# Expert stage as straight code, with SyncE's loads reordered and the last expert sent tile by tile

## The chip, the core and the metric

One core of a Trainium2 chip runs the whole program. The metric is the device time of one execution in microseconds, as the median of several. TensorE (PE) multiplies, VectorE (DVE), ScalarE (ACT) and GpSimd (POOL) do elementwise work, GpSimd also issues the indirect transfers, and SyncE (SP) issues all the plain ones. The engines run side by side and are held together by semaphores.

## The reference, cut to what matters

A transformer block on 8 x 512 tokens of width 128: causal attention with 16 heads, then a mixture of 16 experts with 2 of them for each token. The change is in the second half alone:

```python
slot = flat_e * capacity + pos            # capacity 640 per expert
packed = buf[:E * capacity].reshape(E, capacity, d)          # (16, 640, 128)
h = jax.nn.gelu(jnp.einsum('ecd,edf->ecf', packed, w1) + b1[:, None, :], approximate=False)
expert_out = jnp.einsum('ecf,efd->ecd', h, w2) + b2[:, None, :]
gathered = eflat[jnp.clip(slot, 0, E * capacity - 1)]
out = (gathered * w).reshape(tokens, k, d).sum(axis=1)
```

All of it is float32, with hidden width 512.

## The kernel before, in words

The attention half is straight code, written out for 64 units (8 batches by 8 pairs of heads). Beside it the router places each normed token, and GpSimd scatters the token rows (128 values and a number that tells where the result goes) into `packed` in HBM, 640 rows for each expert. The function `experts` is the second half. Its 16 experts e alternate between two buffers of each kind, `par` = e mod 2: `xe` (the rows, 322.5 KB), `w1` and `w2` (256 KB each), `xeT_hi`/`xeT_lo`, `w1_hi`/`w1_lo`, `hT`, `ye`.

Work on one expert, with the lines of the profile:

- SyncE loads w2 (L1105), w1 (L1100) and the rows (L1096).
- TensorE transposes the five row tiles into `bank_x` (`slots_in`, L1291). VectorE splits them into a high and a low part (`slots_out`, L1178 to L1184; the last step counts `s_xT`). VectorE also splits w1 (`split_w1`, L1190 and L1192, counted by `s_w1s`).
- TensorE multiplies in four chunks (`hidden`, L1306, twelve products for two chunks). ScalarE applies gelu to each chunk (L1273).
- TensorE makes the five output tiles (`outputs`, L1319; two records a product, eight a tile). VectorE adds the bias (`add_bias`, L1230) in two parts, tiles 0 and 1, then 2 to 4, each counted by `s_ye`. GpSimd sends each tile to `results` with one indirect transfer (L1152).

TensorE's order in one turn for expert e is: `hidden(e)` chunks 0 and 1, `outputs(e-1)` tiles 0 and 1, `hidden(e)` chunks 2 and 3, `slots_in(e+1)`, `outputs(e-1)` tiles 2 to 4. The last expert has no `slots_in` behind it: `outputs(14)` is cut in tiles 0 to 2 and tiles 3 and 4, and `outputs(15)` follows.

VectorE's order is `split_w1(e)`, `add_bias(e-2, 0)`, `slots_out(e)`, `add_bias(e-2, 1)`.

SyncE's order in one turn for e is written out in the loop: wait until w1(e) is split and load w1(e+2); wait until the rows of e are split and load the rows of e+2; wait for the second bias part of e and load w2(e+2). Read from one such wait to the next, what follows the second bias part of expert e is w2(e+2), w1(e+3), rows(e+3), in this order, because the other two waits have long been met by then.

All engines run the experts in loops (`Fori`) whose body holds two experts. `settle` is a semaphore increment that follows each wait against a register value. In front of the loops TensorE runs six 128x512 products (L1326) that nobody reads, started by `s_late`, which GpSimd raises when it comes to the last pair of its eight row scatters (L118, L1142).

After the last expert SyncE waits for all transfers to `results`, loads them back in 16 pieces (L1127), VectorE and ScalarE weight them with the gates and add them (L1253, L1258, L1280), and SyncE stores the output (L1130).

Of the kernel before, what the change touches and what calls it, by code (L numbers as in the profile page):

```python
# [8 lines left out]
ALU = mybir.AluOpType  # L9
# [3 lines left out]
P = 128  # L13
B, T, C = 8, 512, 128
H, D = 16, 64
TPB = T // P
# [1009 lines left out]
def experts(nc, x, xn2, scatter_at, routed, w1, w2, b1, b2, ident, s_mark, s_at, s_rows, s_scat, s_routed, s_w1, s_w2, s_b,  # L1026
# [7 lines left out]
    with ExitStack() as ctx:  # L1034
# [51 lines left out]
        s_out = sem("s_out")  # L1086
        s_late = sem("s_late")

        with nc.Block() as block:  # L1089

            @block.sync
            def _(sp):
                def load_slots(e, par):
                    src = packed_view[:, e] if isinstance(e, int) else \
                        packed_view[:, bass.ds(e, 1)].rearrange("p e j c -> p (e j) c")
                    sp.dma_start(xe[:, par, :, :], src).then_inc(s_xe[par], 16)  # L1096

                def load_w1(e, par):
                    src = w1_in[e] if isinstance(e, int) else w1_in[bass.ds(e, 1)].rearrange("e p f -> p (e f)")
                    sp.dma_start(w1[:, par, :], src).then_inc(s_w1[par], 16)  # L1100

                def load_w2(e, par):
                    src = w2_view[:, e] if isinstance(e, int) else \
                        w2_view[:, bass.ds(e, 1)].rearrange("p e c n -> p (e c) n")
                    sp.dma_start(w2[:, par, :, :], src).then_inc(s_w2[par], 16)  # L1105

                sp.wait_ge(s_scat, 16 * TOPK * NT)
                for e in range(2):
                    load_slots(e, e)
                with sp.Fori(0, E // 2 - 1) as k:  # L1110
                    for par in range(2):
                        e = k * 2 + par
                        sp.wait_ge(s_w1s, e + 1)
                        settle(sp, s_mark)
                        load_w1(e + 2, par)
                        sp.wait_ge(s_xT, e + 1)
                        settle(sp, s_mark)
                        load_slots(e + 2, par)
                        sp.wait_ge(s_ye, e * 2 + 3)
                        settle(sp, s_mark)  # L1120
                        load_w2(e + 2, par)

                for par in range(2):
                    sp.wait_ge(s_store[par], 16 * SJ * (E // 2))
                for b in range(B):
                    for k in range(TOPK):
                        sp.dma_start(tiles_of(rows[k], b), results_view[:, k, b]).then_inc(s_back[b], 16)  # L1127
                for b in range(B):
                    sp.wait_ge(s_res, b + 1)
                    sp.dma_start(out_tiles[:, b], tiles_of(rows[0], b)).then_inc(s_out, 16)  # L1130
                sp.wait_ge(s_out, 16 * B)

            @block.gpsimd
            def _(pool):
                g = nc.gpsimd

                pool.wait_ge(s_at, B)
                pool.wait_ge(s_rows, B)
                settle(pool, s_mark)
                for i in range(TPB):  # L1140
                    if i == TPB - 1:
# [4 lines left out]
                def scatter(e, par):  # L1146

                    for j in range(SJ):
                        if j in (0, PART):
                            pool.wait_ge(s_ye, e * 2 + (2 if j == 0 else 3))  # L1150
                            settle(pool, s_mark)
                        g.indirect_dma_start(out=results, out_offset=bass.IndirectOffsetOnAxis(ap=goal[:, par, j:j + 1], axis=0),  # L1152
                                             in_=ye[:, par, j, :], in_offset=None, bounds_check=TOPK * TOKENS - 1,
                                             oob_is_err=False).then_inc(s_store[par], 16)

                with pool.Fori(0, E // 2) as k:
                    for par in range(2):
                        scatter(k * 2 + par, par)

            @block.vector  # L1160
            def _(dve):
                v = nc.vector
                steps = [0]
                dve.sem_inc(s_ye, 1)

                def then(ins):

# [1 line left out]
                    ins.then_inc(s_g, 1)  # L1169
                    dve.wait_ge(s_g, steps[0])  # L1170

                def of_expert(t, e):
                    return t[:, e, :] if isinstance(e, int) else t[:, bass.ds(e, 1), :].rearrange("p a c -> p (a c)")

                def slots_out(e, par):

                    dve.wait_ge(s_xTp, e + 1)
                    v.tensor_copy(of_expert(goals, e), xe[:, par, :, C:ROW].rearrange("p j a -> p (j a)")).then_inc(s_goals, 1)  # L1178
                    v.tensor_copy(xeT_hi[:, par, 0:512], bank_x[:, 0, :])
                    v.tensor_copy(xeT_hi[:, par, 512:CAP], bank_x[:, 1, 0:CAP - 512]).then_inc(s_xhi, 1)  # L1180
                    dve.wait_ge(s_xhi, e + 1)
# [2 lines left out]
                                    in1=xeT_hi[:, par, 512:CAP], op=ALU.subtract).then_inc(s_xT, 1)  # L1184

                def split_w1(e, par):
                    if not isinstance(e, int) or e > 1:
# [31 lines left out]

                def add_bias(e, par, part):  # L1220

                    bias = b2[:, e, :] if isinstance(e, int) else b2[:, bass.ds(e, 1), :].rearrange("p a c -> p (a c)")
                    if part == 0:
                        if not isinstance(e, int) or e > 1:
                            wait(dve, s_store[par], e * (8 * SJ) - 8 * SJ * par)
                        dve.wait_ge(s_goals, e + 1)
                        v.tensor_copy(goal[:, par, :], of_expert(goals, e))
                    lo, n = ((0, PART), (PART, SJ - PART))[part]
                    dve.wait_ge(s_yp, e * 2 + (part + 1))
                    v.tensor_tensor(out=ye[:, par, lo:lo + n, :],  # L1230
                                    in0=bank_y[:, part, 0:n * C].rearrange("p (j c) -> p j c", c=C),
                                    in1=bias[:, None, :].to_broadcast([P, n, C]), op=ALU.add).then_inc(s_ye, 1)

                for e in (2, 3):
# [4 lines left out]
                with dve.Fori(1, E // 2 - 1) as k:  # L1239
                    for e, par in ((k * 2 + 2, 0), (k * 2 + 3, 1)):  # L1240
                        split_w1(e, par)
                        add_bias(e - 2, par, 0)
                        slots_out(e, par)
                        add_bias(e - 2, par, 1)
# [17 lines left out]
            def _(act):  # L1262
# [4 lines left out]
                with act.Fori(0, E // 2) as k:  # L1267
                    for par in range(2):
                        e = k * 2 + par
                        for c in range(FC):  # L1270
                            act.wait_ge(s_hp, e * 4 + (c + 1))
                            settle(act, s_mark)
                            a.activation(hT[:, par, c, :].rearrange("p (h k) -> p h k", h=2), bank_h[:, c % 2, :, 0:HALF],  # L1273
                                         ACT.Gelu, bias=b1[:, bass.ds(e * FC + c, 1)]).then_inc(s_h, 1)

                act.wait_ge(s_gates, 1)
                for b in range(B):
# [6 lines left out]
            def _(pe):  # L1284
# [25 lines left out]
                def outputs(e, par, tiles):  # L1310

                    if 0 in tiles:
                        pe.wait_ge(s_h, e * 4 + 4)
                        pe.wait_ge(s_w2[par], e * 8 + (16 - 8 * par))
                        pe.wait_ge(s_ye, e * 2 + 1)
# [9 lines left out]
                for i in range(6):  # L1325
                    t.matmul(bank_h[:, 1, 1, :], ident[:, :], x[:, 0:TPB, :].rearrange("p a c -> p (a c)"),  # L1326
                             start=True, stop=True)
                slots_in(0, 0)
                hidden(0, 0, (0,))
                slots_in(1, 1)  # L1330
                hidden(0, 0, range(1, FC))

                with pe.Fori(0, E // 2 - 1) as k:
                    for e, par in ((k * 2 + 1, 1), (k * 2 + 2, 0)):
                        hidden(e, par, (0, 1))
                        outputs(e - 1, 1 - par, (0, 1))
                        hidden(e, par, (2, 3))
                        slots_in(e + 1, 1 - par)
                        outputs(e - 1, 1 - par, (2, 3, 4))
# [4 lines left out]
                outputs(E - 1, 1, range(SJ))  # L1344


# [46 lines left out]
```

## Time and profile before

| | |
|---|---|
| median of 3 runs | 1070.25 us (1069.34 to 1071.69) |
| profiled execution, its time | 1071.07 us |
| its span (first to last instruction) | 1069.3 us |
| PE, DVE, ACT, POOL busy | 974.0, 766.4, 692.3, 709.0 us |
| attention and routing | up to some 878 us of the span |
| experts, from the first load of rows to the last transfer to `results` | 878.4 to 1048.1 us |
| reading back, weighting, storing | 1048.1 to 1069.3 us |

A row of the timeline gives start, duration, engine, line, operation and, in brackets, the idle time before it with what ended it. "SPq" is SyncE issuing a transfer; a DMA row in the chain lasts from issue to landing. Durations of matmuls overlap, so a stretch is best read from start to start.

### The profile page before, as it was taken

How to read it: one execution, taken by the hardware profiler on the slowest of the kernel's cores; microseconds unless marked ns; L12 is line 12 of the kernel's file. 1: busy time of each engine (PE TensorE's matmuls, PEld its weight loads, DVE VectorE, ACT ScalarE, POOL GpSimd, SP SyncE). 2: the span in 40 equal slices, each digit the busy share in tenths (PEclk: the TensorE clock that was granted, in tenths of full speed). 3: DMA queues.
4: the chain of work that ended last, by engine and by line, in shares of the span. 5: the costliest groups of instructions: out<-in, count | busy, mean ns of one | idle time of the engine just before them, and what ended most of it. 6: DMA issues, size and time to landing. Idle time of an engine off the chain costs nothing. (4 is left out here: it accounts for less than half of the span.)

```text
span 1069.3 us, 19960 instructions
## 1 busy us (share of the span) xinstructions
PE 974.0 (91%) x6486; PEld 683.8 (64%) x6486; DVE 766.4 (72%) x2235; ACT 692.3 (65%) x1738; POOL 709.0 (66%) x614
## 2 busy tenths in 40 slices
PE   2869999999999999999999999999999958898880
PEld 2546676667666766676666667666765628888880
DVE  4658878887888788879878977888688425344335
ACT  4548868876878588867877886878687304333423
POOL 4757766777778778786887787778677232444461
PEclk9789999999999999999999999999999978999995
DMA  4950000000001001000010010000000112433427
GB/s 150 321 155 21 26 26 16 29 26 29 26 24 36 18 28 34 26 28 24 26 32 23 26 35 29 26 24 26 29 25 25 41 39 61 120 102 113 122 63 246
DMA packets 62234, 60.86 MB, mean 57 GB/s; under 512 B 11143, under 2 KB 46254, under 8 KB 61888
## 3 DMA queue, kind: packets, MB, share of 16 engines
q1 hardware_dynamic: 57536, 52.12, 15.6%
q0 software_dynamic: 4608, 7.62, 2.2%
q8 instruction: 46, 0.75, 0.3%
q14 instruction: 44, 0.36, 0.1%
HBM read 40.26 MB, written 21.31 MB: 58 GB/s over the span
## 5 line engine op out<-in xcount | busy, mean ns | idle before, releaser
L620 DVE CUSTOM_DVE_ANT_0 bank_s<-bank_s,hidden 128x128 f32<-128x128 f32 (+3 forms) x512 | 239.4, 509 | 94.2 <-PE bank_s L880 93.7
L741 ACT ACTIVATE prob<-bank_s,negm 128x128 f32<-128x128 f32 (+3 forms) x512 | 263.3, 523 | 10.1 <-DVE negm L620 10.1
L451 POOL TENSOR_TENSOR swp<-sc,sinw 128x512 f32<-128x512 f32 x128 | 162.1, 1288 | 108.4 <-DVE sc L693 108.4
L880 PE MATMUL bank_s<-qkT 64*128 64x128 f32 (+3 forms) x1024 | 209.0, 485 | 0.0
L430 POOL TENSOR_TENSOR rot<-rot,swp 128x512 f32<-128x512 f32 x128 | 172.1, 1365 | 45.6 <-DVE rot L655 44.2
L921 PE MATMUL bank_t<-ident,prob 128*128 128x128 f32 x1280 | 189.8, 279 | 5.0 <-DVE probT L599 4.0
L444 POOL TENSOR_TENSOR rstd<-ssv,half 128x16 f32<-128x16 f32 x64 | 186.8, 2919 | 5.0
L764 ACT ACTIVATE raw<-bank_m 128x384 f32<-128x384 f32 x248 | 121.4, 490 | 98.5 <-PE bank_m L902 98.4
L921 PEld LDWEIGHTS bank_t<-ident,prob 128*128 128x128 f32 x1280 | 143.1, 141 | 35.8 <-DVE probT L599 20.5
L942 PE MATMUL bank_o<-probT,raw 128*64 128x512 f32 (+3 forms) x1024 | 154.1, 444 | 7.7 <-DVE outT L609 7.2
L1152 POOL DMA_INDIRECT results<-ye,goal x80 | 77.8, 972 | 91.9 <-DVE ye L1230 74.4
L942 PEld LDWEIGHTS bank_o<-probT,raw 128*64 128x64 f32 x1024 | 68.8, 138 | 107.0 <-issue 89.1
L771 ACT ACTIVATE qkT<-bank_m 128x512 f32<-128x512 f32 x128 | 76.9, 601 | 67.3 <-PE bank_m L966 67.1
L880 PEld LDWEIGHTS bank_s<-qkT 64*128 64x128 f32 x1024 | 77.8, 186 | 53.3 <-issue 32.1
L900 PE MATMUL bank_m<-w_hi,xnT_hi 128*128 128x384 f32 x248 | 109.0, 440 | 1.2 <-ACT raw L764 1.2
L599 DVE COPY probT<-bank_t 128x512 f32<-128x512 f32 (+1 forms) x128 | 104.9, 819 | 3.4 <-PE bank_t L921 3.4
L741 ACT ACTIVATION_READ_ACCUMULATOR prob<-bank_s,negm 128x1 f32 x512 | 104.4, 204 | 0.0
L966 PEld LDWEIGHTS bank_m<-ident,rot 128*128 128x128 f32 x512 | 58.2, 143 | 61.3 <-issue 43.4
L966 PE MATMUL bank_m<-ident,rot 128*128 128x128 f32 x512 | 81.4, 282 | 12.0 <-POOL rot L430 10.3
L655 DVE TENSOR_TENSOR rot<-sc,cosw 128x512 f32<-128x512 f32 x128 | 87.1, 720 | 0.0
L782 ACT ACTIVATE probT<-bank_t 128x1024 f32<-128x1024 f32 x64 | 65.6, 1024 | 32.8 <-PE bank_t L921 32.8
L1273 ACT ACTIVATE hT<-bank_h,b 128x640 f32<-128x640 f32 x64 | 50.1, 793 | 56.1 <-PE bank_h L1306 54.1
(130 smaller groups left out, 1601.7 us busy)
## 6 DMA issues: line engine op xcount, KB each, us to landing
invT<-inverse SPq DMA_DIRECT2D x128, 128.0 KB, 2.8
w<-in_w SPq DMA_DIRECT2D x32, 256.0 KB, 3.0
packed<-empty SPq DMA_DIRECT2D x10, 516.0 KB, 5.9
xe<-packed SPq DMA_DIRECT2D x16, 322.5 KB, 4.1
results<-empty SPq DMA_DIRECT2D x8, 512.0 KB, 6.6
inverse<-rinvT SPq DMA_DIRECT2D x256, 1.0 KB
rows<-results SPq DMA_DIRECT2D x16, 256.0 KB, 4.9
x<-in_x SPq DMA_DIRECT2D x8, 256.0 KB, 2.8
```

Of the source, the lines that this page charges most:

```text
L430: g.tensor_tensor(out=rot[:, half_tiles, :], in0=rot[:, half_tiles, :], in1=swp[:, half_tiles, :], op=ALU.add).then_inc(s_rope, 1)
L444: g.tensor_tensor(out=rstd[:, :], in0=ssv[:, :], in1=half[:, 0:1].to_broadcast([P, 16]), op=ALU.pow).then_inc(s_rstd, 1)
L451: last = g.tensor_tensor(out=dst[:, :, :, lo:lo + D // 2], in0=src[:, :, :, hi:hi + D // 2], in1=tab[:, :, None, lo:lo + D // 2].to_broadc ...
L599: v.tensor_copy(probT[:, :, 0:r + 1, r * P:(r + 1) * P], bank_t[:, :, 0:(r + 1) * P].rearrange("p h (j k) -> p h j k", k=P)).then_inc(s_pr ...
L620: v.tensor_tensor_reduce(out=bank_s[:, q % 2, h, 0:(q + 1) * P], in0=bank_s[:, q % 2, h, 0:(q + 1) * P], in1=hidden[:, T - (q + 1) * P:T], ...
L741: return a.activation(prob_tile(h, q), bank_s[:, q % 2, h, 0:(q + 1) * P], ACT.Exp, scale=-1.0, bias=negm[:, q, h:h + 1], accum_out=psums[ ...
L764: a.activation(raw[:, step.slot(2), i, :], projection_bank(n, i, bank_s, bank_m), ACT.Copy).then_inc(s_raw, 1)
L880: last = t.matmul(bank_s[:, q % 2, h, 0:keys], qkT[D * h:D * h + D, par, 0, q * P:keys], qkT[D * h:D * h + D, par, 1, 0:keys], start=True, ...
L900: t.matmul(bank, xnT_hi[:, tokens], w_hi[:, p, :], start=True, stop=False)
L921: last = t.transpose(bank_t[:, h, j * P:(j + 1) * P], prob[:, h, PROB_OFF[r] + j * P:PROB_OFF[r] + (j + 1) * P], ident[:, :])
L942: last = t.matmul(bank_o[D * h:D * h + D, j * P:T], raw[:, step.slot(-1), j, 2 * P + D * h:2 * P + D * h + D], probT[:, h, j, j * P:T], st ...
L966: last = t.transpose(bank_m[:, (2 * a + i) * P:(2 * a + i + 1) * P], rot[:, 2 * w + i, a * P:(a + 1) * P], ident[:, :])
```

## The change

- The loops of all five engines over the experts become straight code. The `settle` increments of these loops go, and so does the first increment of `s_ye`; the waits are on constants.
- SyncE's turn for e is now: wait for w1(e) split, load w1(e+2); wait for the second bias part of e-1, load w2(e+1); wait for the rows of e split, load the rows of e+2. So behind the second bias part of expert e-1 come w2(e+1), rows(e+2), w1(e+3).
- The last expert's five output tiles go to five places in PSUM (`last_bank`), are biased one by one and sent one by one. TensorE's wait for the second bias part of expert 14 moves from tile 0 to tile 2 of expert 15.
- `s_late` is raised before the last row scatter and not before the last two.

```diff
+        def last_bank(j):
+            return (bank_y[:, 0, :], bank_x[:, 0, :], bank_y[:, 1, :], bank_x[:, 1, :], bank_h[:, 0, 0, :])[j]
+        def ye_count(e, part):
+            return 2 * e + part + 1 if e < E - 1 else 2 * (E - 1) + 1 + part
...
-                with sp.Fori(0, E // 2 - 1) as k:
-                    for par in range(2):
-                        e = k * 2 + par
+                for e in range(E - 1):
+                    if e + 2 < E:
                         sp.wait_ge(s_w1s, e + 1)
-                        settle(sp, s_mark)
-                        load_w1(e + 2, par)
+                        load_w1(e + 2, e % 2)
+                    if e > 0:
+                        sp.wait_ge(s_ye, ye_count(e - 1, 1))
+                        load_w2(e + 1, (e + 1) % 2)
+                    if e + 2 < E:
                         sp.wait_ge(s_xT, e + 1)
-                        settle(sp, s_mark)
-                        load_slots(e + 2, par)
-                        sp.wait_ge(s_ye, e * 2 + 3)
-                        settle(sp, s_mark)
-                        load_w2(e + 2, par)
+                        load_slots(e + 2, e % 2)
...
                 for i in range(TPB):
-                    if i == TPB - 1:
-                        pool.sem_inc(s_late, 1)
                     for k in range(TOPK):
+                        if (i, k) == (TPB - 1, TOPK - 1):
+                            pool.sem_inc(s_late, 1)
                         scatter_row(nc, packed, xn2, scatter_at, s_scat, i, k)
...
+                for e in range(E):
                     for j in range(SJ):
-                        if j in (0, PART):
-                            pool.wait_ge(s_ye, e * 2 + (2 if j == 0 else 3))
-                            settle(pool, s_mark)
+                        if e == E - 1:
+                            pool.wait_ge(s_ye, ye_count(e, j))
+                        elif j in (0, PART):
+                            pool.wait_ge(s_ye, ye_count(e, 0 if j == 0 else 1))
...
-                    lo, n = ((0, PART), (PART, SJ - PART))[part]
+                    lo, n = ((0, PART), (PART, SJ - PART))[part] if e < E - 1 else (part, 1)
+                    bank = bank_y[:, part, :] if e < E - 1 else last_bank(part)
...
-                for e in (E - 2, E - 1):
-                    for part in range(2):
-                        add_bias(e, e % 2, part)
+                for part in range(2):
+                    add_bias(E - 2, 0, part)
+                for part in range(SJ):
+                    add_bias(E - 1, 1, part)
...
+                def last_outputs():
+                    pe.wait_ge(s_h, E * FC)
+                    pe.wait_ge(s_w2[1], 16 * (E // 2))
+                    for j in range(SJ):
+                        if j in (0, 2):
+                            pe.wait_ge(s_ye, ye_count(E - 2, j // 2))
+                        for c in range(FC):
+                            last = t.matmul(last_bank(j)[:, 0:C], hT[:, 1, c, j * P:(j + 1) * P], w2[:, 1, c, :],
+                                            start=(c == 0), stop=(c == FC - 1))
+                        last.then_inc(s_yp, 1)
```

## Rows read from the trace of the kernel before

**Rows 1.** Page, part 2: tenths busy of TensorE in 40 slices
```profile
PE   2869999999999999999999999999999958898880
```

**Rows 2.** Waits of PE from 895 to 1040 us: total, times, longest
```profile
PE bank_x L1291 <- DMA xe<-packed: 13.3, 13, 1.3
```

**Rows 3.** Chain that ended last, one turn: start, duration, what
```profile
900.42 0.57 DVE ye L1230
...
901.14 0.37 SPq L1105
...
901.78 0.35 SPq L1100
...
902.38 4.14 DMA xe<-packed
...
906.57 0.77 PE bank_x L1291 x5
...
910.06 0.57 DVE ye L1230
```

**Rows 4.** Timeline of PE: an unstalled turn, and the last one's start
```profile
895.15 0.39 PE L1306 MATMUL bank_h<-xeT_hi,w_hi 128*128 128x320 f32 x1
...
897.00 0.71 PE L1291 MATMUL bank_x<-ident,xe 128*128 128x128 f32 x5
...
900.14 0.39 PE L1306 MATMUL bank_h<-xeT_hi,w_hi 128*128 128x320 f32 x1
...
903.69 0.39 PE L1306 MATMUL bank_h<-xeT_hi,w_hi 128*128 128x320 f32 x1
...
1027.19 0.39 PE L1306 MATMUL bank_h<-xeT_hi,w_hi 128*128 128x320 f32 x1
```

**Rows 5.** Tile xe, 878 to 879 us, the first two loads, issued 0.5 us apart
```profile
DMA to landing us min/median/max: 3.3/3.9/4.4
```

**Rows 6.** DMA view, 884.5 to 890 us: the third load of rows, alone
```profile
q8 instruction: 1, 0.02, 1.4%
...
xe<-packed SPq DMA_DIRECT2D x1, 322.5 KB, 4.2
```

**Rows 7.** Chain, two loads issued back to back by SyncE
```profile
1048.15 0.34 SPq L1127
...
1048.53 0.43 SPq L1127
```

**Rows 8.** Timeline of VectorE: the split of one w1
```profile
915.09 0.46 DVE L1190 CAST w_hi<-w 128x512 fp32r<-128x512 f32 x1 [4.47 <-DMA w<-in_w]
```

**Rows 9.** Groups by line, 840 to 1070 us: ScalarE's table loads
```profile
L1273 ACT ACT_TABLE_LOAD x8 | 10.3, 1283 | 51.8 <-PE bank_h L1306 51.8
```

**Rows 10.** Timeline of VectorE: last bias part of expert 14
```profile
1035.46 0.56 DVE L1230 TENSOR_TENSOR ye<-bank_y,b 128x384 f32<-128x384 f32 x1 [4.02 <-PE bank_y L1319]
```

**Rows 11.** Timeline of POOL: first and last of eight transfers behind it
```profile
1036.87 0.97 POOL L1152 DMA_INDIRECT results<-ye,goal  x1 [1.81 <-DVE ye L1230]
...
1045.81 0.97 POOL L1152 DMA_INDIRECT results<-ye,goal  x1 [0.30 <-issue]
```

**Rows 12.** Timeline of PE: the last expert's outputs
```profile
1036.17 4.70 PE L1319 MATMUL bank_y<-w,hT 128*128 128x128 f32 x40 [0.74 <-DVE ye L1230]
```

**Rows 13.** Timeline of PE: the unread products, and the first transposes
```profile
869.28 8.30 PE L1326 MATMUL bank_h<-x,ident 128*128 128x512 f32 x12 [5.45 <-POOLq L1142]
881.73 1.18 PE L1291 MATMUL bank_x<-ident,xe 128*128 128x128 f32 x5 [4.15 <-DMA xe<-packed]
```

**Rows 14.** Windows: length, PE, PEld, DVE, ACT, POOL busy, clock, DMA, GB/s
```profile
881.75:882.00 0.25, 0.25 (x2) 0.25 (x3) 0.00 (x0) 0.00 (x0) 0.00 (x0) 0.87 1.01 317
```

**Rows 15.** Windows, the same columns: attention, and the experts' loops
```profile
100.00:800.00 700.00, 697.33 (x4634) 462.13 (x4632) 581.93 (x1722) 532.70 (x1405) 532.79 (x432) 1.00 0.09 27
900.00:1030.00 130.00, 116.69 (x922) 113.29 (x921) 51.86 (x132) 50.90 (x61) 64.20 (x66) 1.00 0.38 111
```

**Rows 16.** DMA view, 100 to 800 us: packets of instructions, MB, share
```profile
q8 instruction: 38, 0.62, 0.4%
q14 instruction: 36, 0.29, 0.1%
```

More of the change, by code:

```diff
@@ L1163, in _ @@
                 steps = [0]
-                dve.sem_inc(s_ye, 1)
                 def then(ins):
@@ L1186, in split_w1 @@
                 def split_w1(e, par):
-                    if not isinstance(e, int) or e > 1:
+                    if e > 1:
                         dve.wait_ge(s_hp, e * 4 - 4)
@@ L1220, in add_bias @@
                 def add_bias(e, par, part):
-                    bias = b2[:, e, :] if isinstance(e, int) else b2[:, bass.ds(e, 1), :].rearrange("p a c -> p (a c)")
                     if part == 0:
-                        if not isinstance(e, int) or e > 1:
+                        if e > 1:
                             wait(dve, s_store[par], e * (8 * SJ) - 8 * SJ * par)
                         dve.wait_ge(s_goals, e + 1)
-                        v.tensor_copy(goal[:, par, :], of_expert(goals, e))
-                    lo, n = ((0, PART), (PART, SJ - PART))[part]
+                        v.tensor_copy(goal[:, par, :], goals[:, e, :])
+                    lo, n = ((0, PART), (PART, SJ - PART))[part] if e < E - 1 else (part, 1)
+                    bank = bank_y[:, part, :] if e < E - 1 else last_bank(part)
                     dve.wait_ge(s_yp, e * 2 + (part + 1))
                     v.tensor_tensor(out=ye[:, par, lo:lo + n, :],
-                                    in0=bank_y[:, part, 0:n * C].rearrange("p (j c) -> p j c", c=C),
-                                    in1=bias[:, None, :].to_broadcast([P, n, C]), op=ALU.add).then_inc(s_ye, 1)
-                for e in (2, 3):
+                                    in0=bank[:, 0:n * C].rearrange("p (j c) -> p j c", c=C),
+                                    in1=b2[:, e, None, :].to_broadcast([P, n, C]), op=ALU.add).then_inc(s_ye, 1)
+                for e in range(2, E):
                     split_w1(e, e % 2)
@@ L1266, in _ @@
                 act.wait_ge(s_b, 32)
[L1267 to L1274, printed above, removed]
+                for e in range(E):
+                    for c in range(FC):
+                        act.wait_ge(s_hp, e * 4 + (c + 1))
+                        a.activation(hT[:, e % 2, c, :].rearrange("p (h k) -> p h k", h=2), bank_h[:, c % 2, :, 0:HALF],
+                                     ACT.Gelu, bias=b1[:, e * FC + c:e * FC + c + 1]).then_inc(s_h, 1)
                 act.wait_ge(s_gates, 1)
@@ L1327, in _ @@
                              start=True, stop=True)
+                def last_outputs():
[4 more added lines that the diff above has]
+                            pe.wait_ge(s_ye, ye_count(E - 2, j // 2))
+                        for c in range(FC):
+                            last = t.matmul(last_bank(j)[:, 0:C], hT[:, 1, c, j * P:(j + 1) * P], w2[:, 1, c, :],
+                                            start=(c == 0), stop=(c == FC - 1))
+                        last.then_inc(s_yp, 1)
                 slots_in(0, 0)
@@ L1331, in _ @@
                 hidden(0, 0, range(1, FC))
[L1333 to L1339, printed above, removed]
+                for e in range(1, E - 1):
+                    par = e % 2
+                    hidden(e, par, (0, 1))
+                    outputs(e - 1, 1 - par, (0, 1))
+                    hidden(e, par, (2, 3))
+                    slots_in(e + 1, 1 - par)
+                    outputs(e - 1, 1 - par, (2, 3, 4))
                 hidden(E - 1, 1, (0, 1))
@@ L1343, in _ @@
                 outputs(E - 2, 0, (3, 4))
-                outputs(E - 1, 1, range(SJ))
+                last_outputs()
 def rope_tables():
```

34 lines of the change are left out of this document (9 added, 25 removed).

## The prediction, made before the changed kernel ran

> **What bounds the kernel now.** I read the slices of the page first. TensorE is nine tenths busy almost throughout, and the digits fall only where the experts begin, within them and after them [rows 1]. The diff touches the experts only, so the next view is TensorE's waits there: 13 waits for the rows of an expert, 13.3 us in all, and nothing else worth naming [rows 2]. The chain that ended last shows why those rows are late [rows 3]. It is a ring. The second bias part of expert e-1 ends (900.42 + 0.57 = 900.99); SyncE, which had been waiting for just that, issues w2 at 901.14, w1 at 901.78 and the rows at 902.38; they land 4.14 us later; TensorE transposes them (906.57), makes three output tiles, and the next second bias part ends at 910.63. The reader should see that nothing in this ring needs the bias except w2. The rows wait behind it only because one queue issues all three in order.
>
> How long a turn takes: `hidden` chunks 0 and 1 of expert 2 start at 900.14, those of expert 15 at 1027.19, which is 127.05 us for 13 turns, 9.77 us each [rows 4]. A turn without a stall can be put together from the same rows: 895.15 to 900.14 is its second half (4.99) and 900.14 to 903.69 its first (3.55), so 8.54 us is what TensorE alone needs. 13 x (9.77 - 8.54) = 16.0 us is the most that the reordering can give. It is more than the 13.3 of the waits because matmuls also stop overlapping at each stall.
>
> **The change part by part.** *The loads.* After the bias part come w2, rows, w1 instead of w2, w1, rows. w1(e+2) needs only that w1(e) is split, which happens at the start of the turn before; it goes out behind the rows, and one whole turn is left for it to land. VectorE's split of w1 now starts 4.47 us late, waiting for w1 [rows 8]; this goes, but it freed nobody on the path. The new ring, step by step: first transpose to the end of the second bias part, 910.63 - 906.57 = 4.06 us, and in the unstalled turn 900.99 - 897.00 = 3.99 [rows 3, 4]; I take 4.03. Bias to w2 issue at most 0.15 [rows 3]. w2 issue to rows issue: two loads issued back to back stand 0.38 apart at the start [rows 7], 0.5 for the first two loads of rows [rows 5], I take 0.48. Landing to transpose 0.05 (902.38 + 4.14 to 906.57). The ring is then 4.71 us plus the landing time of the rows; before, 1.39 stood in place of 0.63 between bias and issue of the rows.
>
> The landing time in the new order is not in the trace, so it is bounded. Below by 3.3 us, the first load of rows with nothing ahead of it and others behind; above by 4.4, the second one, with 322.5 KB issued 0.5 us ahead of it [rows 5]. In the new order 256 KB stand 0.48 us ahead. Scaling what the load ahead cost by the size gives 3.3 + 1.1 x 256/322.5 = 4.2; against it stands that with both 256 KB loads ahead, though earlier, it took only 4.14 [rows 3]. I take 4.0 as an estimate. The ring is then 8.71 us, 0.17 over TensorE's 8.54: still the rows, but barely. The gain is 13 x (9.77 - 8.71) = 13.8 us. With 3.3 the ring is shorter than 8.54 and the gain is 16.0; with 4.4 it is 13 x 0.66 = 8.6 us.
>
> *Straight code.* TensorE shows no idle time at the loop's branches; all of its waits are those of rows 2, so it gains nothing of its own there. ScalarE drops seven of eight table loads of 1.28 us, which came while it had nothing to do [rows 9]: nothing. The `settle` increments lie within the 0.15 us from bias to issue. What it adds is code to fetch. The attention part fetched 74 packets of instructions for 12825 instructions of the window's row, 173 a packet [rows 15, 16]; the loops' 2102 instructions would be some 12 packets. TensorE is busy for 697.33 of 700 us in that straight part, so supply does not hold it. But a packet can lie in the way of rows: the third load of rows, alone, took 4.2 us where the first took 3.3, and a packet of instructions came in just then [rows 6]. So up to 0.9 us on a load that meets one. The rows' transfer fills some 3 of 8.7 us, so about 4 of 12 packets meet one; the nearest bounds are 0 and 4 x 0.9 = 3.6, and I take 0.6, since the engine hit is one of sixteen and must be the last.
>
> The Trainium skill (DMA: Bandwidth & Descriptors, "Queues, rings and completion order") says that each DMA engine takes turns between the queue rows it has work for, a packet at a time, so code would indeed share the engines with the rows; that speaks against this part of the change. Rows 6 agree with it so far, with 4.2 against 3.3 us. The other rule (Runtime: NRT & Kernel Launch, "Instruction fetch mechanics") is that a taken branch outside the fetched pages stalls while straight code streams; by it straight code would give TensorE something, where rows 2 leave nothing to give.
>
> *The last expert.* The second bias part of expert 14 ends at 1036.02 [rows 10]. GpSimd then sends its three tiles and the five of expert 15, eight transfers from 1036.87 to 1045.81, 1.277 us apart without a gap [rows 11]. TensorE starts expert 15's outputs at 1036.17 after waiting 0.74, and needs 4.70 us [rows 12]; tile j is ready long before its transfer's turn, already now. Biasing tile by tile takes away the 0.74 on TensorE and brings the first tile earlier, but GpSimd is what ends last. Nothing. If GpSimd were not behind, it would be worth the 0.7 and some of the bias; it is behind by three transfers. The added waits on GpSimd cost nothing while it lags.
>
> *The unread products.* They start one scatter later, about 1.3 us, so at most 1.3 us nearer to the first transposes, before which TensorE sits idle for 4.15 us [rows 13]. The clock falls from 2.4 to 1.2 GHz just after those start [rows 14]. If it falls later, the transposes take 0.71 instead of 1.18 [rows 4, 13], 0.5 us on the path. Bounds: -0.5 (a later rise) and +1.9 (if the clock stays up throughout); I take 0.2.
>
> **Sum.** 13.8 - 0.6 + 0 + 0.2 = 13.4 us. The profiled span of 1069.3 becomes 1055.9, and its time of 1071.07 becomes 1057.7. The median lies 0.8 below that execution, so I predict 1070.25 - 13.4 = 1056.9 us.
>
> **The rivals.** *TensorE becomes the bound outright.* If the rows land in 3.8 us or less, every stall goes and the gain is 16.0, less a little for code: 1054.5 us, or 1052.8 with the clock kept up. For it: no w1 is ahead any more. Against it: the 4.2 of a lone load [rows 6].
>
> *The transfer gives back what the order gained.* If w2 close ahead costs as much as in rows 5, or code comes in between often, the landing is 4.4 to 4.7 us: the gain is 13 x 0.66 = 8.6 down to 13 x 0.36 = 4.7, so 1061.7 to 1065.6 us.
>
> *The order changes nothing*: if what holds the rows back were not SyncE's queue but the split of the rows' buffer, the time would be about 1070. The chain goes through the bias and not through `xeT_lo`, so hardly.
>
> *Slower.* One mechanism: straight code is fetched where a loop was not, and each of some ten more packets stalls TensorE. A transfer takes 3.3 us or more from issue to landing [rows 5]; if that were exposed ten times, 33 us would be lost and the time would be 1070.25 - 13.4 + 33 = 1089.9. It decides from 1.3 us a packet. Against it: 74 packets in attention with TensorE 99.6% busy.
>
> **How the numbers follow.** My forecast, 1055 to 1060: 0.55. TensorE the bound, 1052 to 1055: 0.22. Slow landing, 1060 to 1067: 0.15. No change: 0.03. Slower: 0.05. The range 1052.5 to 1062 takes the first two and the better end of the third. About 0.2% (2.1 us) is what a measurement can tell from no change. Faster 0.92, same 0.03, slower 0.05.
>
> **What would show it.** After: SyncE's rows issued 0.6 us after each second bias part, w1 behind them; TensorE's 13 waits for the rows down from 1.0 to about 0.1 to 0.2 us each; VectorE no longer waiting for w1; eight transfers of GpSimd still 1.28 us apart at the end, ending some 10 us after the last bias part of expert 14. The prediction is wrong if the rows' landing moves out of 3.8 to 4.4, if TensorE shows gaps inside `hidden` or `outputs` (code), or if the end is shorter than now.

## The result and the profile after

The changed kernel takes 1055.27 us (median, 1054.86 to 1056.35) where the kernel before took 1069.8 us beside it (1069.24 to 1071.69): a ratio of 0.9862, with a 95% interval of 0.985 to 0.9874. That is 14.5 us less. The prediction was 1056.9 us, a gain of 13.4. The profiled execution took 1055.64 us with a span of 1053.9, against 1071.07 and 1069.3.

The slices of the page, as in [rows 1]: the row ends in 67999980 where it ended in 58898880.

```profile
PE   2869999999999999999999999999999867999980
```

TensorE's waits between 895 and 1040 us, as in [rows 2], and the landing of the 16 loads of rows (least, median, most):

```profile
PE bank_x L1275 <- DMA xe<-packed: 1.4, 2, 1.1
```

```profile
DMA to landing us min/median/max: 3.0/3.6/5.3
```

Of 13 waits two are left. The ring of [rows 3] is broken up; SyncE's own timeline shows the new order, w2 (L1108), rows (L1102), w1 (L1105):

```profile
900.16 0.37 SPq L1108 DMA_DIRECT2D w<-in_w  x1
900.58 0.51 SPq L1102 DMA_DIRECT2D xe<-packed  x1
901.13 0.52 SPq L1105 DMA_DIRECT2D w<-in_w  x1
```

TensorE's timeline: the start of `hidden` for expert 2, for expert 3, and for expert 15 (as in [rows 4]), and the transposes of one of the two stalled turns:

```profile
899.29 0.39 PE L1290 MATMUL bank_h<-xeT_hi,w_hi 128*128 128x320 f32 x1
...
907.82 0.39 PE L1290 MATMUL bank_h<-xeT_hi,w_hi 128*128 128x320 f32 x1
...
923.02 0.76 PE L1275 MATMUL bank_x<-ident,xe 128*128 128x128 f32 x5 [1.07 <-DMA xe<-packed]
...
1012.18 0.39 PE L1290 MATMUL bank_h<-xeT_hi,w_hi 128*128 128x320 f32 x1
```

A turn is now 907.82 - 899.29 = 8.53 us, TensorE's own 8.54. The 13 turns take 1012.18 - 899.29 = 112.89 us where they took 127.05, a gain of 14.16; 1.87 us above 13 x 8.54 are lost in a few turns. The rest of the 15.4 us between the spans is outside the turns: 0.85 ahead of 899.29 (it was 900.14) and 0.39 behind 1012.18 (1053.9 - 1012.18 = 41.72, it was 1069.3 - 1027.19 = 42.11). In the profiles of the other kernels below, which have the same attention code, the first hidden products start anywhere from 883.2 to 885.7 us, so the 0.85 can't be put down to the change.

One of the two late landings, in the chain that ended last:

```profile
916.68 0.57 DVE ye L1223
...
917.26 0.37 SPq L1108
...
917.67 5.30 DMA xe<-packed
...
923.02 0.76 PE bank_x L1275 x5
```

The rows were issued 0.42 us after the bias part (917.25) and needed 5.30 us, where the median is 3.6. The trace also keeps 16 completion marks for each load (the core has 16 DMA engines): here 15 of them stand within 3.50 us of the issue, and one alone at 5.30. The DMA view of 919.17 to 919.67 us, inside that load, has a packet of code:

```profile
q8 instruction: 1, 0.02, 12.8%
```

The end, as in [rows 10] and [rows 11]: the second bias part of expert 14, and on GpSimd the first and the last of eight transfers behind it.

```profile
1020.45 0.56 DVE L1223 TENSOR_TENSOR ye<-bank_y,b 128x384 f32<-128x384 f32 x1 [4.02 <-PE bank_y L1304]
```

```profile
1021.78 0.97 POOL L1153 DMA_INDIRECT results<-ye,goal  x1 [1.91 <-DVE ye L1223]
...
1030.72 0.97 POOL L1153 DMA_INDIRECT results<-ye,goal  x1 [0.30 <-issue]
```

From the bias part to the last transfer it is 10.27 us, against 10.35 before.

### The profile page after: what moved, and what is told of

It is laid out like the page before. It is cut to its first block and busy times, and to the rows that moved or that the text cites. A ratio compares the mean times of both kernels' runs of the same rounds, so it can differ in the third digit from the quotient of the medians.

```text
span 1053.9 us, 19296 instructions
## 1 busy us (share of the span) xinstructions
PE 971.2 (92%) x6486; PEld 684.4 (65%) x6486; DVE 767.0 (73%) x2238; ACT 684.1 (65%) x1731; POOL 713.2 (68%) x614
## 5 line engine op out<-in xcount | busy, mean ns | idle before, releaser
L118 POOL DMA_INDIRECT packed<-xn,scatter_at x64 | 71.3, 1115 | 23.9 <-issue 23.5
```

## The experiments

Diffs are against the changed kernel unless another is named. Ratios are to the kernel before, run on the same chip.

### straight_old: straight code with the old order of loads

```diff
-                for e in range(E - 1):
...
-                    if e > 0:
-                        sp.wait_ge(s_ye, ye_count(e - 1, 1))
-                        load_w2(e + 1, (e + 1) % 2)
...
+                for e in range(E - 2):
+                    sp.wait_ge(s_w1s, e + 1)
+                    load_w1(e + 2, e % 2)
+                    sp.wait_ge(s_xT, e + 1)
+                    load_slots(e + 2, e % 2)
+                    sp.wait_ge(s_ye, ye_count(e, 1))
+                    load_w2(e + 2, e % 2)
```

> Straight code, but SyncE's order of before: behind each second bias part come w2, w1, rows. Theory (the order gives nearly everything): the rows are again issued after w2 and w1; without the loop's register work the second bias part stands some 1.1 us before the issue and not 1.39, the landing is about 4.1 us, so TensorE waits some 0.7 us for the rows in each of 13 turns; time 1066 us (1064 to 1068), a gain of 4 of the 14.5 us. Rival (the straight code itself is what gives): within 2 us of the changed kernel, 1054 to 1057 us. A second rival, straight code alone gives nothing and code packets cost: 1070 to 1072 us.

Measured: 1069.53 us, ratio 0.9978 (0.9966 to 0.999). TensorE waits 12.5 us for rows in 12 turns. Chain, one turn:

```profile
909.94 0.57 DVE ye L1220
...
910.53 0.37 SPq L1108
...
910.94 0.51 SPq L1105
...
911.49 4.50 DMA xe<-packed
```

The straight code, with the changed end of the last expert, gives 0.1 to 0.34% of the time, about 2 us, so the order gives nearly everything. But my expectation of 1066 was wrong too, and the rows say why. The rows go out 0.98 us after the bias part (911.49 - 910.51) where it was 1.39 in [rows 3], and land after 4.50 instead of 4.14: bias to landing is 5.48 us against 5.53. Over all turns the gain is a little larger: in the kernel before the rows go out 1.39 and 1.75 us after the bias part in turn, with a median of 5.71 us from bias to landing; in the nine turns of straight_old without a packet of 16 KB inside the load the median is 5.49. Issuing them 0.4 to 0.8 us sooner behind the same two loads brought some 0.2. VectorE's second bias parts show the rest:

```profile
929.35 0.56 DVE L1220 TENSOR_TENSOR ye<-bank_y,b 128x384 f32<-128x384 f32 x1 [0.80 <-PE bank_y L1301]
938.93 0.56 DVE L1220 TENSOR_TENSOR ye<-bank_y,b 128x384 f32<-128x384 f32 x1 [0.80 <-PE bank_y L1301]
949.92 0.56 DVE L1220 TENSOR_TENSOR ye<-bank_y,b 128x384 f32<-128x384 f32 x1 [0.80 <-PE bank_y L1301]
```

An ordinary turn is 9.58 us, 0.2 less than the 9.77 of before, but one is 10.99 and a later one 11.05; both hold a load of rows that landed after 5.9 to 6.0 us with a packet of code inside it. So eleven turns add up to 108.2 us, as before (108.1).

### loops_new and loops_again: the loops of before with the new order

Against the kernel before; turns 0, 13 and 14 are written out around the loop in the same order:

```diff
-                with sp.Fori(0, E // 2 - 1) as k:
...
+                with sp.Fori(0, E // 2 - 2) as k:
+                    for e, par in ((k * 2 + 1, 1), (k * 2 + 2, 0)):
+                        sp.wait_ge(s_w1s, e + 1)
+                        settle(sp, s_mark)
+                        load_w1(e + 2, par)
+                        sp.wait_ge(s_ye, e * 2 + 1)
+                        settle(sp, s_mark)
+                        load_w2(e + 1, 1 - par)
+                        sp.wait_ge(s_xT, e + 1)
+                        settle(sp, s_mark)
+                        load_slots(e + 2, par)
```

> Loops of before on every engine, only SyncE's order is new (w2, rows, w1 behind the second bias part). Theory: the rows are issued 0.8 us after the bias part (register work between the two loads), landing 3.5 us, so the ring of 8.4 us is just under TensorE's 8.54: no wait for rows, and no code packets delay a landing, so no landing over 4.1 us; time 1055 us (1053.5 to 1057), the same as the changed kernel within 1.5 us. Rival (straight code carries part of the gain): 1058 to 1063 us, with TensorE waiting 0.3 us or more in most turns.

> The loops of before with SyncE's new order, again, since its first runs ranged from 1056.3 to 1060.1. Theory (loops cost TensorE nothing once the rows are in time): a ratio of 0.986 to 0.987, as the changed kernel. Rival (the loops cost 1.5 us even so): 0.9877 or above again.

Measured: 1058.5 us, ratio 0.9877 (0.9859 to 0.9895), and on another chip 1056.57 us, 0.9881 (0.9866 to 0.9896). Waits of TensorE from 895 to 1040 us in the first one, and landings:

```profile
PE bank_y L1330 <- DVE ye L1241: 0.7, 1, 0.7
PE bank_x L1302 <- DMA xe<-packed: 0.5, 1, 0.5
```

```profile
DMA to landing us min/median/max: 3.3/3.5/4.3
```

The new order alone, with every loop kept, gives 13.2 us (1071.71 - 1058.5) and 12.6 us (1069.13 - 1056.57). The view has landings for half of the 16 loads only, none of these over 4.3 us; the wait of 0.5 us is for one of the others. From 900 to 1030 us two packets of code of 16 KB come in, where the changed kernel has eight. Both ratios lie 0.0015 and more above the changed kernel's, as the rival said, but the intervals overlap with 0.985 to 0.9874, so whether the loops cost 1.5 us is not settled. Where it could come from can be seen. With the loops the rows go out 0.86 us after the bias part and not 0.42, so a load has 0.4 us less before TensorE waits for it. In loops_again TensorE waits 0.9 us for rows in four turns, three of them for landings of 4.0 us with no code near, and its 13 turns take 113.77 us, 2.75 above 13 x 8.54, where the changed kernel has 1.87. In loops_new's trace, which is its fastest execution, they take 112.08.

### rows_first: the rows ahead of the bias wait in SyncE's turn

```diff
                     if e + 2 < E:
                         sp.wait_ge(s_w1s, e + 1)
                         load_w1(e + 2, e % 2)
+                        sp.wait_ge(s_xT, e + 1)
+                        load_slots(e + 2, e % 2)
                     if e > 0:
                         sp.wait_ge(s_ye, ye_count(e - 1, 1))
                         load_w2(e + 1, (e + 1) % 2)
-                    if e + 2 < E:
-                        sp.wait_ge(s_xT, e + 1)
-                        load_slots(e + 2, e % 2)
```

> The changed kernel with the rows taken out from behind the bias wait altogether: per turn w1(e+2), rows(e+2), then the wait for the bias and w2(e+1). Theory (what is left after the change are the landings of 4.5 and 5.3 us): the rows have a whole turn to land, all 13 waits of TensorE for rows are zero, also the 1.07 and 0.31 us; time lower than the changed kernel by 1 to 2.2 us, 1053.3 us. Rival (the rest of the time over TensorE's own is not the rows): no change against 1055.3 us, and idle time of TensorE shows up elsewhere.

Measured: 1053.84 us, ratio 0.9829 (0.9813 to 0.9845). The only wait of TensorE for rows from 878 to 1050 us is the one for the very first load:

```profile
PE bank_x L1274 <- DMA xe<-packed: 4.1, 1, 4.1
```

Every wait in the turns is gone, although the same number of code packets comes in (8 of 16 KB and 5 of 8 KB from 900 to 1030 us in both). So the waits left after the change were late landings and nothing else. But the rows are not free of the bias wait, as SyncE's timeline shows:

```profile
901.09 0.37 SPq L1108 DMA_DIRECT2D w<-in_w  x1
901.51 0.50 SPq L1105 DMA_DIRECT2D w<-in_w  x1
902.06 0.43 SPq L1102 DMA_DIRECT2D xe<-packed  x1
```

They still go out behind w2 and w1, in the order of the kernel before, because the one queue stands at the bias wait of w2. What is new is that they are the rows of e+3 and not of e+2 behind the second bias part of expert e-1: they have a turn more to land, and even a landing of 6.0 us (the last completion mark of the load issued at 902.06) holds nobody up. From the start of the first hidden products to the last bias part of expert 14 it is 134.07 us here and 1020.45 - 884.10 = 136.35 in the changed kernel.

### rows_ahead_w2: rows still behind the bias, but ahead of w2

```diff
                     if e > 0:
                         sp.wait_ge(s_ye, ye_count(e - 1, 1))
-                        load_w2(e + 1, (e + 1) % 2)
                     if e + 2 < E:
                         sp.wait_ge(s_xT, e + 1)
                         load_slots(e + 2, e % 2)
+                    if e > 0:
+                        load_w2(e + 1, (e + 1) % 2)
```

It ran beside the changed kernel once more, on one chip:

> The changed kernel once more, beside the three that follow, on one chip. Expected by every theory: a ratio to the kernel before of 0.986 within 0.0015, which is what the others of this call are read against.

> The rows still wait for the second bias part, but go out ahead of w2: behind the bias part come rows, w2, w1. Theory (a landing is set by what is queued ahead of the rows, not by their own issue time): bias to issue falls from 0.42 to about 0.02 us and the landing from 3.5 to 3.1 us or less where no code comes in; even a landing that meets code, 4.5 us at most, ends in time, so TensorE has no wait or one of under 0.3 us; 1 to 1.5 us faster than the changed kernel of this call. Rival (landing is fixed at 3.5 to 4 whatever is ahead): landing stays 3.5, gain in the landing instant 0.4 us only, and the long landings still leave waits of 0.6 to 0.9 us.

Measured: 1053.33 us, ratio 0.984 (0.9814 to 0.9866); the changed kernel beside it 1056.13 us, 0.9861 (0.9834 to 0.9888). The intervals overlap, but the traces agree with the medians: the 13 turns take 111.32 us against 113.34. The waits for rows are gone but for one, of 0.15 us, in a turn of 8.90; a packet of 16 KB came in 2.1 us after that load's issue, and one of its completion marks is missing from the trace. Landings (of half of the 16 loads), then SyncE:

```profile
DMA to landing us min/median/max: 3.0/3.2/4.4
```

```profile
908.12 0.37 SPq L1102 DMA_DIRECT2D xe<-packed  x1
908.53 0.53 SPq L1108 DMA_DIRECT2D w<-in_w  x1
```

With nothing ahead, and w2 0.41 us behind, a landing takes 3.2 us, with w2 0.42 us ahead 3.5, with w2 and w1 ahead 4.1 (the kernel before) to 4.5 (straight_old). This is the price list that the prediction lacked: w2 costs the rows 0.3 us, w1 another 0.6 to 1.0.

### more_code: 80 semaphore increments more a turn on SyncE

```diff
                         load_w1(e + 2, e % 2)
+                    for i in range(80):
+                        sp.sem_inc(s_mark, 1)
                     if e > 0:
```

> The changed kernel with 80 semaphore increments more per turn on SyncE, between its load of w1 and its wait for the bias, where it is idle: some 1200 instructions more, about 4 or 5 packets of code more between 900 and 1030 us. Theory (packets of code lengthen landings of rows): more landings over 4.1 us than the 2 of the changed kernel, TensorE waits in 3 to 6 turns, 0.5 to 3 us slower than the changed kernel of this call. Rival (the long landings have another cause, bound to the start of the expert stage): the same two or three long landings at the same turns, time the same within 0.5 us.

Measured: 1055.73 us, ratio 0.9859 (0.9834 to 0.9885), the same as the changed kernel beside it. The packets of code from 900 to 1030 us, and TensorE's waits:

```profile
q8 instruction: 8, 0.13, 0.5%
q14 instruction: 12, 0.10, 0.3%
```

```profile
913.21 0.77 PE L1277 MATMUL bank_x<-ident,xe 128*128 128x128 f32 x5 [0.23 <-DMA xe<-packed]
...
923.12 0.77 PE L1277 MATMUL bank_x<-ident,xe 128*128 128x128 f32 x5 [1.17 <-DMA xe<-packed]
...
941.54 0.77 PE L1277 MATMUL bank_x<-ident,xe 128*128 128x128 f32 x5 [1.14 <-DMA xe<-packed]
```

My expectation failed. SyncE's code comes in the small packets of 8 KB (12 instead of 5), and the waits hardly grow. The one of 0.23 us is new against the changed kernel, but last_two_parts, with only five such packets, has it at the same turn (0.22 us), so it can't be put down to the added ones. The two big waits stand at the same two turns as in the changed kernel (0.76 and 1.16 us in its second run), where a packet of 16 KB comes in. The rival's words, the same landings at the same turns, hold, but its reading of another cause doesn't follow: see below.

### last_two_parts: the last expert in two parts again

```diff
-            return 2 * e + part + 1 if e < E - 1 else 2 * (E - 1) + 1 + part
+            return 2 * e + part + 1
...
-                for part in range(SJ):
+                for part in range(2):
                     add_bias(E - 1, 1, part)
...
-                last_outputs()
+                outputs(E - 1, 1, range(SJ))
```

> The changed kernel with the last expert in two parts as before. Theory (GpSimd's eight transfers end last): nothing, 1055.3 us within 0.5; TensorE again waits 0.7 us at the last outputs, and the eight transfers stand 1.28 us apart and end 10.3 us after the second bias part of expert 14. Rival (tile by tile shortens the end): 0.7 us or more slower, 1056.0 to 1057.0 us.

Measured: 1056.88 us, ratio 0.9854 (0.9838 to 0.9871) against the changed kernel's 0.9862 (0.985 to 0.9874): no difference. VectorE's last bias part of expert 14, GpSimd's last transfer, and TensorE's last outputs:

```profile
1022.00 0.56 DVE L1221 TENSOR_TENSOR ye<-bank_y,b 128x384 f32<-128x384 f32 x1 [4.01 <-PE bank_y L1302]
```

```profile
1032.27 0.97 POOL L1151 DMA_INDIRECT results<-ye,goal  x1 [0.31 <-issue]
```

```profile
1022.71 4.70 PE L1302 MATMUL bank_y<-w,hT 128*128 128x128 f32 x40 [0.74 <-DVE ye L1221]
```

10.27 us, to the hundredth what it is tile by tile, with TensorE's 0.74 us back.

### late_back: the unread products started two scatters ahead again

```diff
-                    for k in range(TOPK):
-                        if (i, k) == (TPB - 1, TOPK - 1):
-                            pool.sem_inc(s_late, 1)
+                    if i == TPB - 1:
+                        pool.sem_inc(s_late, 1)
+                    for k in range(TOPK):
```

> The changed kernel with the unread products started before the last two scatters as before. Theory of the prediction: worth 0.2 us, so the time is 0 to 0.5 us above the changed kernel of this call; the idle time of TensorE ahead of the first transposes grows by less than 1.3 us. Rival (the clock is kept for the first experts by the later start): 1 to 1.9 us slower, with the clock up at the first hidden products in the changed kernel and down here.

Measured: 1056.45 us, ratio 0.9872 (0.9846 to 0.9898), beside 0.9861 (0.9834 to 0.9888): nothing that can be told from none. TensorE's idle time ahead of the first transposes is 4.37 us against 3.86. The granted clock is at half through the first hidden products in both. The transposes take 1.33 us here and 1.23 in the changed kernel beside it, but the clock also comes back later there: from the first transposes to the first hidden products of expert 2 it is 18.13 us (881.00 to 899.13) against 18.10 (881.00 to 899.10).

### rows_first_cut and cut_ahead: what the end hangs on

The first is rows_first with expert 14 biased and sent as three tiles and two, the second also makes both groups ahead of the last hidden chunks:

```diff
+        def cut(e):
+            return PART + 1 if e == E - 2 else PART
...
-                    lo, n = ((0, PART), (PART, SJ - PART))[part] if e < E - 1 else (part, 1)
+                    lo, n = ((0, cut(e)), (cut(e), SJ - cut(e)))[part] if e < E - 1 else (part, 1)
...
```

GpSimd's waits and `outputs` use the same cut. In cut_ahead also:

```diff
-                outputs(E - 2, 0, (0, 1, 2))
-                hidden(E - 1, 1, (2, 3))
-                outputs(E - 2, 0, (3, 4))
+                outputs(E - 2, 0, (0, 1, 2, 3, 4))
+                hidden(E - 1, 1, (2, 3))
```

> Rows ahead of the bias wait, and expert 14 biased and sent as three tiles and two (the way TensorE makes them) instead of two and three. If GpSimd's row of transfers is what ends last, as the prediction has it, seven transfers and not eight stand behind the last bias part of expert 14, and that part is 0.14 us shorter: the last transfer starts 8.6 us and not 10.0 after that part begins, some 1.4 us faster than rows_first's ratio of 0.983, so 0.9817. Rival (GpSimd is already behind before that point, or the end hangs on something else): no difference from 0.983.

> As rows_first_cut, and TensorE makes all five output tiles of expert 14 ahead of the last expert's hidden chunks 2 and 3. Theory: GpSimd then sends without a gap from expert 13's second part on, and only 0.2 us more are to be had, although the last bias part of expert 14 comes 1.8 us earlier; TensorE gets an idle time of some 1 us ahead of the last outputs that costs nothing. Rival (the end follows TensorE's bias parts): 1.8 us faster than rows_first_cut, or slower by the idle time.

Measured: 1053.24 us, ratio 0.9842 (0.9828 to 0.9855), and 1052.2 us, 0.9835 (0.982 to 0.985). The times don't tell the cut from rows_first's 0.9829 (0.9813 to 0.9845). The traces do. VectorE's last bias part of expert 14 and GpSimd's last transfer in rows_first:

```profile
1019.46 0.56 DVE L1222 TENSOR_TENSOR ye<-bank_y,b 128x384 f32<-128x384 f32 x1 [4.02 <-PE bank_y L1303]
```

```profile
1029.73 0.97 POOL L1152 DMA_INDIRECT results<-ye,goal  x1 [0.30 <-issue]
```

and in rows_first_cut:

```profile
1019.76 0.42 DVE L1226 TENSOR_TENSOR ye<-bank_y,b 128x256 f32<-128x256 f32 x1 [2.99 <-PE bank_y L1307]
```

```profile
1029.03 0.97 POOL L1156 DMA_INDIRECT results<-ye,goal  x1 [0.30 <-issue]
```

9.27 against 10.27 us. I had expected 1.4 less; GpSimd is still sending the third tile when the last bias part is done, so 0.4 of it is not there to be had. In cut_ahead that bias part comes at 1016.41, and the last transfer at 1027.44. Counted from the first hidden products (885.69 and 884.10) the last transfer is at 143.34 us in both. TensorE being 1.8 us earlier with expert 14, and idle for 0.88 us ahead of the last outputs, changes nothing at all. What the end hangs on is GpSimd's row of transfers and the bias part that starts it. GpSimd was not behind before that: it waited for the first bias part of expert 14, in rows_first_cut and in cut_ahead:

```profile
1017.54 0.97 POOL L1156 DMA_INDIRECT results<-ye,goal  x1 [0.91 <-DVE ye L1226]
```

```profile
1015.96 0.97 POOL L1156 DMA_INDIRECT results<-ye,goal  x1 [0.92 <-DVE ye L1226]
```

Counted from the first hidden products both stand at 131.85 and 131.86 us, and from there on ten transfers stand 1.28 us apart. cut_ahead brings only the second bias part forward, which GpSimd doesn't wait for.

### cut_awake: nine unread products in place of six

Against rows_first_cut:

```diff
-                for i in range(6):
+                for i in range(9):
                     t.matmul(bank_h[:, 1, 1, :], ident[:, :], x[:, 0:TPB, :].rearrange("p a c -> p (a c)"),
```

> As rows_first_cut, with nine unread products instead of six ahead of the first transposes. Theory: TensorE's idle time ahead of them falls from some 4 us to 1 to 2 us, its clock stays at 2.4 GHz through the first hidden products, and the first outputs start 0.8 to 1.9 us earlier against the first load of rows: 1 to 1.5 us faster than rows_first_cut. Rival (the clock falls in the 2 us gap behind the transposes anyway, or the products run into the rows' landing): no gain, or up to 1 us slower.

Measured: 1051.18 us (1051.14 to 1051.7), ratio 0.9828 (0.9814 to 0.9841), beside 1053.24 (1052.04 to 1054.07) for rows_first_cut on the same chip. TensorE's timeline and the clock (seventh number) behind it:

```profile
880.42 0.77 PE L1278 MATMUL bank_x<-ident,xe 128*128 128x128 f32 x5 [1.03 <-DMA xe<-packed]
883.16 0.41 PE L1293 MATMUL bank_h<-xeT_hi,w_hi 128*128 128x320 f32 x1 [1.97 <-DVE xeT_lo L1179]
```

```profile
884.00:885.00 1.00, 1.00 (x9) 0.99 (x7) 0.17 (x1) 0.61 (x1) 0.00 (x0) 0.68 0.78 175
885.00:886.00 1.00, 1.00 (x5) 1.00 (x5) 0.75 (x3) 0.99 (x2) 0.00 (x0) 0.50 0.90 236
```

The transposes take 0.77 us where rows_first_cut has 1.33, and the first hidden products follow at the full clock; but it falls to half at about 884.4 and is back at about 887.8. First transposes to first hidden products shrinks from 3.30 to 2.74 us, and from there to the last transfer from 143.34 to 143.05: 0.85 us in all. The medians lie 2.06 us apart; the rest is ahead of the first transposes, which start at 880.42 and 882.39, and these starts range from 879.87 to 882.39 in the traces of the other kernels too, so it can't be put down to the products. This is the fastest of the kernels run, by its median and by its ratio, though the intervals of the ratios overlap.

## Why the prediction was right, and where it was off

**The ring.** Right: the waits for rows were the bound, and the order is what frees TensorE. loops_new and loops_again have only the order and get 13.2 and 12.6 us, where the changed kernel got 14.5; straight_old has the rest of the change without the order and gets 0.2% of the time, 2 us. The ceiling of 16.0 us was right too: a turn is 8.53 us.

**The landing time** is the step that was mis-sized. I took 4.0 us from bounds of 3.3 and 4.4, so the ring of 8.71 us was to stay the bound by 0.17. Scaling the load ahead by its size charged 0.9 us for w2; the runs show 0.3 (3.5 against 3.2 with nothing ahead). And against the lower end I held the lone load with 4.2 [rows 6], though I had myself noted that code came in there. The traces of rows_first_cut and cut_ahead have a load of rows alone with no code, the fourth one: 2.74 and 2.87 us. By the prediction's own sign, a landing outside 3.8 to 4.4 us, this term was wrong: of the 13 landings in the turns nine are under 3.8 and two over 4.4. The ring of the kernel before had a smaller slip too: 1.39 us between bias and rows holds for every second turn, the others have 1.75. With 3.5, and 0.42 instead of 0.63 us between bias and issue, the ring is 8.0 us, below TensorE's 8.54, in every turn that meets no code. So the likeliest case didn't come true and the rival did, in which TensorE becomes the bound outright. The two lay 2.4 us apart, and that the measured time still fell into the band of the likeliest case, by 0.27 us, is luck.

**Code packets.** I took 0.6 us; the turns lost 1.87, most of it in two landings of 5.3 and 4.5 us, each with a packet of 16 KB inside. rows_first, which can't wait for a late landing, has none of it. The term was named and its bound of 3.6 held it.

**The sum.** Predicted 13.8 - 0.6 + 0.2 = 13.4. In the traces 16.03 - 1.87 = 14.16 in the turns, and 0.85 and 0.39 outside them. The two errors, 2.2 and 1.3 us, have opposite signs, so the total came out closer than its terms; that too is luck.

**The last expert** at nothing, and GpSimd's transfers as the reason: right, shown by last_two_parts. But GpSimd is not behind of itself: before the eight transfers it waited 1.81 us for the bias part [rows 11], and taking one tile out from behind that part gave 1.0 us (rows_first_cut). **The unread products** at 0.2: too small to be told from nothing (late_back), and in the traces the clock's later rise takes back what the transposes gain; that the clock stays up throughout did not happen. **ScalarE's tables** at nothing: one load is left of eight, and TensorE has no wait for ScalarE in the turns before or after.

**Slower by fetched code**: from 895 us to the last outputs TensorE shows no gap within `hidden` or `outputs` in any straight kernel. The code cost something, but through the rows' landing and not through TensorE's supply, at 13 packets in the expert stage.

## What to carry to other kernels

Where one queue issues several loads behind one wait, ask of each whether it needs that wait, and put what the busiest engine needs next ahead of the rest: here a landing hung on what was queued ahead of it more than on its own issue time. A load with a whole turn more to land (rows_first) doesn't care about what delays it; moving it forward by one place (rows_ahead_w2) took nearly all of the waits too, and the times don't tell the two apart (0.9829 and 0.984, intervals overlapping). In a queue that issues in order, check in the trace which wait a load really stands behind. Where one engine works off a row of operations at the end (here GpSimd's transfers), work of the others inside that row is free; what counts is when the row starts and how long it is.

## What was not expected of the hardware

A packet of 16 KB of code that comes in while a load of rows is under way lengthens it by 1 us and more, unless it comes near the end or after it. In the changed kernel: packet 1.5 to 2.0 us after the issue, landing 5.3 us; 0.5 to 1.0 us after, 4.5; 2.5 to 3.0 us after, 3.5; 4.5 to 5.0 us after, 3.4. The second run of the same kernel has it 1.5 to 2.0 us after the issue twice, with 5.0 and 5.4 us, and once 4.5 to 5.0 us after, with 3.5. With w2 and w1 ahead, where the load itself takes longer, a packet 3.0 to 3.5 us after the issue still went with a landing of 6.0 (straight_old).

No run moved a packet alone, but loads with nothing ahead of them come near it. The third load of rows has a packet of 16 KB 0.9 to 2.0 us after its issue in the kernel before, straight_old and rows_first_cut, and lands after 4.2, 4.5 and 4.6 us; in more_code the packet starts with the issue, and the last completion mark stands at 3.5. The fourth load in rows_first_cut and cut_ahead has none, and lands after 2.7 and 2.9. The completion marks show that the delay is in one of sixteen: in those three long landings 15 marks stand within 3.05 to 3.16 us and one alone at 4.2 to 4.6, and in the changed kernel's landings of 5.3 and 4.5 us 15 stand within 3.50 and 3.58. That this mark belongs to the engine that carries the packet is still argued, since the trace doesn't name the engines.

Packets of 8 KB do less. Seven more of them added nothing that can be told (more_code). One that came in 1.5 to 2.0 us after the issue went with landings of 4.0 us in both runs of the changed kernel, 4.1 in late_back and 4.4 in last_two_parts. But landings scatter by half a microsecond without any code too: 4.1 in the changed kernel, 3.9 to 4.0 in loops_again.

Issuing a load 0.4 to 0.8 us sooner behind two others brought its landing forward by some 0.2 us (straight_old).
